# Input-row statistics one tile slot earlier, with a buffer per pair, and x1 normalisation as add and multiply

### What is the reference?

```
x = x + attention(layernorm(x), adj)      # 16 graphs, 1024 nodes, 256 features
x = x + ffn(layernorm(x))                 # 8 experts, gate from the mean over the graphs

attention(h, adj):
    Wh = h @ W.T;  ei = Wh @ a1;  ej = Wh @ a2
    e  = leaky_relu(ei[:, :, None] + ej[:, None, :], 0.2), -inf where adj == 0
    return softmax(e) @ Wh
layernorm(x) = (x - mean) / sqrt(var + 1e-5)
ffn: w = softmax(mean_over_graphs(h) @ Wr + br)
     y = relu(bn(relu(bn(h @ W1 + b1)) @ W2 + b2)) @ Wo + bo;  sum over experts of w * y
```

### What was edited?

The statistics of a pair of input tiles, and the GpSimd steps that make `xs_rstd` of them, are done one slot earlier (head step -1 to 2 in the old count), and the four buffers have a place for each of the four pairs of a graph instead of two in turn. The mean of x1 is stored negated; ScalarE's square adds it as a bias, and GpSimd's normalisation is add and multiply where it was subtract and multiply.

```diff
-        x1_sum, x1_mean, x1_squares = (sb(n, [P, 4]) for n in ("x1_sum", "x1_mean", "x1_squares"))
+        x1_sum, x1_negmean, x1_squares = (sb(n, [P, 4]) for n in ("x1_sum", "x1_negmean", "x1_squares"))
-        xs_stats, xs_mv = sb("xs_stats", [P, 2, 2, 6]), sb("xs_mv", [P, 2, 2, 2])
-        xs_vareps, xs_rstd = sb("xs_vareps", [P, 2, 2]), sb("xs_rstd", [P, 2, 2])
+        xs_stats, xs_mv = sb("xs_stats", [P, HEADS, 2, 6]), sb("xs_mv", [P, HEADS, 2, 2])
+        xs_vareps, xs_rstd = sb("xs_vareps", [P, HEADS, 2]), sb("xs_rstd", [P, HEADS, 2])
...
-        def head_at(k, u, last):
-
-            g = u + 3
+        def head_at(k, u, last, ahead=3):
+
+            g = u + ahead
             if g < 0:
                 return None
             off = g // TB + 1
             return None if last and off >= 2 else (off, g % TB)
+
+        def stats_at(k, u, last):
+
+            found = head_at(k, u, last, 4)
+            return found if found and found[1] < HEADS else None
...
-                    pool.tensor_scalar(n1_sb[t1 % 2][:, :], x1_sb[t1 % 4][:, :], x1_mean[:, t1 % 4:t1 % 4 + 1],
-                                       x1_rstd[:, t1 % 4:t1 % 4 + 1], ALU.subtract, ALU.mult) \
+                    pool.tensor_scalar(n1_sb[t1 % 2][:, :], x1_sb[t1 % 4][:, :], x1_negmean[:, t1 % 4:t1 % 4 + 1],
+                                       x1_rstd[:, t1 % 4:t1 % 4 + 1], ALU.add, ALU.mult) \
                         .then_inc(S["n1_ready"], 1)
-                head = head_at(k, u, last)
-                if head and head[1] < HEADS:
-                    head_rstd((2 * k + head[0]) * HEADS + (head[1] + 1), head[1])
+                stats = stats_at(k, u, last)
+                if stats:
+                    head_rstd((2 * k + stats[0]) * HEADS + (stats[1] + 1), stats[1])
...
-                    act.activation(x1_mean[:, pc], x1_sum[:, pc], ACT.Copy, scale=1.0 / D) \
-                        .then_inc(S["x1_mean_ready"], 1)
+                    act.activation(x1_negmean[:, pc], x1_sum[:, pc], ACT.Copy, scale=-1.0 / D) \
+                        .then_inc(S["x1_negmean_ready"], 1)
...
-                    act.activation(x1_deviation, x1_sb[pt % 4][:, :], ACT.Square, scale=-1.0, bias=x1_mean[:, pc],
+                    act.activation(x1_deviation, x1_sb[pt % 4][:, :], ACT.Square, bias=x1_negmean[:, pc],
                                    accum_out=x1_squares[:, pc]).then_inc(S["x1_squares_ready"], 1)
...
-                stats = bool(head) and step < HEADS
                 if stats:
-                    head_stats(hb, step, hi, k + (head[0] // 2 + 1))
+                    head_stats(2 * k + stats[0], stats[1], stats[0] % 2, k + (stats[0] // 2 + 1))
...
                 if stats:
-                    head_mean_var(hb, step, ok)
+                    head_mean_var(2 * k + stats[0], stats[1], ok)
```

More of the change, by code:

```diff
@@ L225, in attention_block @@
             pT_ready pT_hi_ready pT_lo_ready attn_ready den_ready inv_ready x1_ready
-            x1_mean_ready x1_squares_ready x1_vareps_ready x1_rstd_ready n1_ready n1_added
+            x1_negmean_ready x1_squares_ready x1_vareps_ready x1_rstd_ready n1_ready n1_added
             w12_hi_ready w12_lo_ready bn_psum bn_cols_ready bn_eps_ready bn_rsqrt_ready
@@ L355, in _, with head_rstd @@
             pool.wait_ge(S["const_zero"], 6)
-            def head_rstd(c, step):
-                i = step % 2
+            def head_rstd(c, i):
                 pool.wait_ge(S["xs_mv_ready"], c)
@@ L550, in head_wh @@
                     act.activation(wh_hi[i][:, t, :], acc[:, 1 - c, 0:D], ACT.Copy,
-                                   scale=xs_rstd[:, j % 2, 1 - c:2 - c]).then_inc(S["wh_hi_ready"], 1)
+                                   scale=xs_rstd[:, j, 1 - c:2 - c]).then_inc(S["wh_hi_ready"], 1)
             def head_ej(b, i):
@@ L611, in slot @@
                 if post:
-                    act.wait_ge(S["x1_mean_ready"], pn)
-                    act.activation(x1_deviation, x1_sb[pt % 4][:, :], ACT.Square, scale=-1.0, bias=x1_mean[:, pc],
+                    act.wait_ge(S["x1_negmean_ready"], pn)
+                    act.activation(x1_deviation, x1_sb[pt % 4][:, :], ACT.Square, bias=x1_negmean[:, pc],
                                    accum_out=x1_squares[:, pc]).then_inc(S["x1_squares_ready"], 1)
@@ L658, in head_stats @@
                 for c in range(2):
-                    dve.bn_stats(xs_stats[:, j % 2, c, :], x_sb[i][:, 2 * j + c, :]).then_inc(S["xs_stat"], 1)
+                    dve.bn_stats(xs_stats[:, j, c, :], x_sb[i][:, 2 * j + c, :]).then_inc(S["xs_stat"], 1)
             def head_mean_var(b, j, waited):
@@ L664, in head_mean_var @@
                 for c in range(2):
-                    last = dve.bn_aggr(xs_mv[:, j % 2, 1 - c, :], xs_stats[:, j % 2, c, :])
+                    last = dve.bn_aggr(xs_mv[:, j, 1 - c, :], xs_stats[:, j, c, :])
                 last.then_inc(S["xs_mv_ready"], 1)
@@ L670, in head_wh @@
                 for c in range(2):
-                    t, rstd = 2 * j + c, xs_rstd[:, j % 2, 1 - c:2 - c]
+                    t, rstd = 2 * j + c, xs_rstd[:, j, 1 - c:2 - c]
                     dve.wait_ge(S["wh_hi_ready"], b * TB + (t + 1))
@@ L674, in head_wh @@
                         dve.tensor_tensor(e_cols[i][:, t - 1:t + 1, :], acc[:, :, D:DX],
-                                          xs_rstd[:, j % 2, :].unsqueeze(2).to_broadcast([P, 2, 2]), ALU.mult)
+                                          xs_rstd[:, j, :].unsqueeze(2).to_broadcast([P, 2, 2]), ALU.mult)
                     dve.scalar_tensor_tensor(wh_lo[i][:, t, :], acc[:, 1 - c, 0:D], rstd, bits(wh_hi[i][:, t, :]),
@@ L726, in slot @@
                     if stats:
-                        dve.wait_ge(S["xs_stat"], 2 * (hb * HEADS + step + 1))
+                        dve.wait_ge(S["xs_stat"], 2 * ((2 * k + stats[0]) * HEADS + stats[1] + 1))
                     dve.wait_ge(S["pT_hi_ready"], n)
```

### What does the profiler show before the change?

One profiled execution on the slowest core, in us unless ns is written; L12 is line 12 of the kernel. 1 busy time (PEld: TensorE's weight loads), 2 busy tenths in 40 slices (PEclk: granted clock), 3 DMA queues, 4 the chain that ended last, 5 costly groups with the idle time before them and its releaser, 6 DMA issues.

```text
span 3053.3 us, 42543 instructions
## 1 busy us (share of the span) xinstructions
PE 2929.1 (96%) x14806; PEld 2449.3 (80%) x14806; DVE 1946.5 (64%) x2843; ACT 1701.8 (56%) x2620; POOL 819.0 (27%) x894
## 2 busy tenths in 40 slices
PE   7898988889899999999999999999999999999998
PEld 7787878878788888888888888888888888888887
DVE  7788878787655556655555555555555555555654
ACT  7787877777654444445444444444444444444444
POOL 5888878788710000000000000000000000010000
PEclk9999999999899999999999999999999999999999
DMA  4343434343310000000000000000000000000000
GB/s 152 126 137 122 137 127 137 122 142 116 105 56 15 21 21 14 14 14 14 14 14 14 14 27 14 14 14 14 14 14 14 14 27 14 14 14 14 14 14 14
DMA packets 86038, 145.60 MB, mean 48 GB/s; under 512 B 7745, under 2 KB 63465, under 8 KB 86001
## 3 DMA queue, kind: packets, MB, share of 16 engines
q1 hardware_dynamic: 86000, 145.13, 14.4%
HBM read 111.52 MB, written 33.59 MB: 48 GB/s over the span
## 4 chain that ended last, share of the span: by engine, by line
PE 73%; DVE 0%; ACT 0%; issue 0%
PE z_ps L52 16%; PE z_ps L54 16%; PE z_ps L53 16%; PE y_ps L54 8%; PE y_ps L53 8%; PE y_ps L52 8%; PE turn_ps L927 1%; PE turn_ps L937 1%; PE y_ps L1012 0%; PE y_ps L961 0%; PE turn_ps L961 0%; ACT h L1044 0%; DVE h_lo L1142 0%; DVE h L1136 0%; DVE xT_lo L1112 0%; DVE ffn_x L1149 0%
## 5 line engine op out<-in xcount | busy, mean ns | idle before, releaser
L1044 ACT ACTIVATE h<-z_ps,bn_shift,bn_scale 128x512 f32<-128x512 f32 x1024 | 741.9, 775 | 1077.4 <-PE z_ps L54 1075.9
L1123 DVE TENSOR_TENSOR h_lo<-h,h_hi 128x1024 fp32r<-128x1024 f32 x256 | 322.8, 1261 | 762.8 <-ACT h_hi L1061 762.8
L86 POOL TENSOR_TENSOR ffn_vareps<-ffn_mv,ln_eps 128x4 f32<-128x4 f32 x32 | 6.5, 203 | 1879.0 <-DVE ffn_mv L80 1879.0
L52 PE MATMUL z_ps<-h_hi,w_hi 128*128 128x512 f32 x1024 | 410.1, 400 | 0.0
L54 PE MATMUL y_ps<-h_hi,wo_lo 128*128 128x512 f32 x1024 | 407.5, 398 | 0.0
L52 PE MATMUL z_ps<-xT_hi,w_hi 128*128 128x512 f32 x1024 | 405.7, 396 | 0.1
L53 PE MATMUL z_ps<-xT_lo,w_hi 128*128 128x512 f32 x1024 | 405.4, 396 | 0.0
L54 PE MATMUL z_ps<-h_hi,w_lo 128*128 128x512 f32 x1024 | 405.4, 396 | 0.0
L53 PE MATMUL y_ps<-h_lo,wo_hi 128*128 128x512 f32 x1024 | 405.2, 396 | 0.0
L54 PE MATMUL z_ps<-xT_hi,w_lo 128*128 128x512 f32 x1024 | 405.2, 396 | 0.0
L53 PE MATMUL z_ps<-h_lo,w_hi 128*128 128x512 f32 x1024 | 404.6, 395 | 0.0
(11 more groups left out here) (128 smaller groups left out, 4990.3 us busy)
## 6 DMA issues: line engine op xcount, KB each, us to landing
adj_sb<-in_adj SPq DMA_DIRECT2D x128, 512.0 KB, 3.4
x_sb<-in_x SPq DMA_DIRECT2D x64, 256.0 KB, 2.8
x_scratch<-x_sb SPq DMA_DIRECT2D x128, 128.0 KB, 1.8
ffn_x<-x_scratch SPq DMA_DIRECT2D x32, 512.0 KB, 3.3
out<-ffn_x SPq DMA_DIRECT2D x32, 512.0 KB, 2.9
w_stage<-in_L_ffn_W SPq DMA_DIRECT2D x16, 256.0 KB, 4.0
w_bc<-w_scratch SPq DMA_DIRECT2D x8, 512.0 KB, 7.5
w_bc<-in_L_ffn_Wo SPq DMA_DIRECT2D x4, 512.0 KB, 5.8
```

Of the source, the lines that this page charges most:

```text
L52: pe.matmul(out, w_hi, x_hi, start=first, stop=False)
L86: pool.tensor_tensor(self.vareps[:, :], self.mv[:, :, 1], self.ln_eps[:, :], ALU.add) \
L1044: return act.activation(dst[:, m, :], src[:, m, :], ACT.Relu, bias=bn_shift[layer][:, col], scale=bn_scale[layer][:, col])
L1123: dve.tensor_tensor(h1_lo[i][:, :, :], h1[:, :, :], bits(h1_hi[i][:, :, :]), ALU.subtract) \
```

### How long did it take before?

| | us |
|---|---|
| time, median of 3 runs | 3055.14 (3052.9 to 3057.78) |
| span of the profiled execution | 3053.3 |
| PE busy | 2929.1 (96%) |
| DVE busy | 1946.5 (64%) |
| ACT busy | 1701.8 (56%) |
| POOL busy | 819.0 (27%) |

### What did the forecast say?

It took the attention stage as bound by a 6.9 us loop per head slot through xs_rstd, making TensorE wait 58.5 us for wh_lo; 70% of that, about 41 us off 3055, gave 3014 us, range 2994 to 3045.

### Faster or slower?

The edit saved 3.5% of the run time.

| | before | after |
|---|---|---|
| time, median, us | 3054.2 (3052.9 to 3057.78, 4 runs) | 2947.2 (2946.45 to 2948.3, 4 runs) |
| span of the profiled execution, us | 3053.3 | 2944.7 |
| ratio after / before | | 0.9649, 95% interval 0.9637 to 0.966 |

What follows compares the result with a forecast made beforehand.

Steps and rivals of the forecast that it cites:

- the wait before the score transposes: TensorE's second wait in the attention stage, 27.4 us before the change; the prediction said it would grow.
- the normalisation keeps its form, and I give add for subtract nothing: GpSimd's normalisation of x1, 1.23 us in the slot shown: going from subtract to add was given no gain.
- The loop: Head slots: ScalarE's square, GpSimd's steps, xs_rstd, wh_hi take 6.9 us per slot against TensorE's 6.0 to 6.3; the move cuts it.
- The ceiling: Most that could be gained in the attention stage: TensorE's 58.5 us of waiting for wh_lo, in 21 waits.
- The side that was named against it: GpSimd, 82% busy, stays pacer through row_den and x1 variance; no wait gained, extra 1 us per period, 3070 us; slower 0.04.

### Why was the prediction wrong?

**What was right.** That TensorE's idle time in the attention stage can be gained, that in the kernel before its wait for wh_lo (the part of the projected rows that VectorE writes) goes back to GpSimd through xs_rstd (the scale of the input rows, which GpSimd makes), and that the kernel gets faster. For the move of the statistics by itself the forecast was 41 us, 70% of the 58.5 us of that wait. With the move alone the kernel took 3023.3 us against 3054.2, 31 us gained, within the range given. That this is near is in part luck: the wait itself fell by only 10 us, to 48.8, and another 9 us came from the wait before the score transposes, which was expected to grow.

**The step that failed: "the normalisation keeps its form, and I give add for subtract nothing".** With the negated mean and the add alone, and the statistics in their old slot, the kernel took 2975.8 us: 78 of the 107 us. GpSimd's normalisation of a tile of 128 x 256 is 1219 ns at its shortest with subtract and multiply and 546 ns with add and multiply. GpSimd's time was the scarce thing: with both parts kept and the shorter instruction done twice per tile, the kernel took 3012.5 us, so that an instruction nobody waits for took back 65 us.

**The loop was put in the wrong slots.** The prediction costed a loop of 6.9 us (ScalarE's square of a tile, GpSimd's steps, xs_rstd, ScalarE's wh_hi) in each of the four long slots, where input rows are transposed. It took ScalarE's 106.3 us of waiting for xs_rstd, in 53 times, as about 2 us each. One wait in each period was 4.97 us, 14 of them making 70 of the 106 us, and the rest were 1.5 us and less; it read the slot of a short one. The long wait is a debt made in the other four, the light ones, which are shorter than the 4.5 us given as the least: squares come 4.1 to 4.3 us apart there and GpSimd, with subtract, needed 4.5 to 5.0 us per tile, plus a 1.27 us weight split. It fell from 0.7 to 3.9 us behind, and at the first long slot TensorE stood for almost 4 us. Doing the add form twice in the light slots alone brought 3016.0 us, in the long slots alone 2949.7 us, against 2947.2 us for once.

The main cause of the result is thus that GpSimd, with the shorter instruction (546 ns for 1219), no longer builds up the debt in the light slots that stopped TensorE once in eight tiles: 78 of the 107 us come with that alone. The move of xs_rstd brought the other 29 us: ScalarE's remaining wait for it (53.6 us with the add form alone) went, and TensorE's wait before the score transposes fell from 39.0 to 14.2 us. Without the shorter instruction the move left the stops in place, 48.8 us in 14 times, since GpSimd's debt then came by row_den (the softmax row sum that GpSimd passes to VectorE), for which VectorE waited 49.2 us.

**The ceiling was too low, as it left the clock out.** It was set at the 58.5 us of one wait. After each stop TensorE's granted clock was 0.50 for some 5 us, once in eight tiles; stretch by stretch that sums to 34 us of TensorE's busy time before and to none after. The second wait, before the score transposes, was expected to grow, and fell from 27.4 to 14.2 us. Together idle time fell by 59 us and busy time by 41 us in the stretch compared.

**The side that was named against it** was that GpSimd in order stays the pacer through row_den. That is what happened when only the statistics moved, though its price was wrong: 3070 us was given, and the kernel still gained 31 us. The add form undid it: VectorE's wait for row_den, 49.2 us with the move alone, is 3.3 us with both.

### What carries over to other kernels?

An engine that is 80% busy over a period can be the one that sets it, if its work per step is constant and the others' steps are short and long in turn: compare its time per step with the shortest steps, and look whether its lag behind its producer grows from step to step. A mean wait can hide one long wait per period, so look at the longest one too. A helper's instruction that nobody waits for is then worth shortening, and doing it twice in one half of the slots at a time shows where it hurts. A stop of TensorE of some us is to be priced with the half-clock stretch that the trace shows behind it.

### What did the runs show of the hardware?

- On GpSimd the same two-operation instruction on 128 x 256 fp32 took 1216 to 1219 ns at its shortest as subtract and multiply and 546 to 550 ns as add and multiply. With nothing moved, the add form alone showed the same 550 ns. Why add is shorter no run here shows.
- GpSimd instructions came about 1 us longer when they met VectorE's mask instruction, which reads two tiles of SBUF. The one that starts at 531.54 us in the kernel before took 2.20 us, while VectorE ran that instruction from 531.25 us for 1.38 us. The section "Who interferes with whom" of the Trainium skill's page "SBUF — State Buffer" says that a VectorE instruction with two SBUF inputs and a GpSimd instruction that reads SBUF exclude each other, the later one waiting for the whole of the first; the trace agrees, as 532.6 (the end of VectorE's) plus 1.2 us is near the 533.7 at which GpSimd's ended. The time of a GpSimd instruction is thus best read at its shortest. Such lengthening was also part of the debt: of the 15.7 us that GpSimd took from 513.15 to 528.81 us in the kernel before, about 5.4 us is time above the shortest of each instruction (an estimate from its rows).
- After almost 4 us without matmuls the granted clock stood at 0.50 for about 5 us of busy matmuls, and TensorE ran 16 matmuls in them. After stops of 3.1 to 3.5 us it fell as well (0.51 with the move alone); in the kernels whose longest wait for wh_lo was 1.0 us or less it stayed at 1.00.
